# One list of graph windows shortened from eleven groups to ten, its last nodes moved to another list

## The edit

Nodes with two extra edges whose number is 49,670 or more (the last 330) are no longer put on the list of two; their edges fall to the list of the rest. The expected length of the list of two drops, so that its count of groups, computed from the sizes, is 10; the other counts stay 78 and 4. One more VectorE operation applies the condition on the node number, and the limits of the lists follow the new lengths.

```diff
--- before.py
+++ after.py
@@ -14,7 +14,8 @@
 RUN = WINDOW - STRIDE + 1
 FAR = 1 << 16
 MARGIN = 200
-SPREAD = (100, 60, 60)
+SPILL = 330
+SPREAD = (100, 60, 44)
 ONE, TWO, MANY = 1, 2, 3
 FIRST = -3
 INDEX, GATHER, SELECT, TOTAL, OUT = 3, 4, 5, 6, 7
@@ -69,12 +70,15 @@
     ONES = MORE * math.exp(-MORE / N)
     TWOS = ONES * MORE / N / 2
     REST = max(MORE - ONES - 2 * TWOS, 0)
+    SPILLED = TWOS * SPILL / N
     COUNTS = tuple(max(-(-int(n + 2 * math.sqrt(v)) // per), 1) for n, v, per in (
-        (ONES, ONES, WINDOW), (TWOS, TWOS, WINDOW), (REST, 3 * REST, STRIDE)))
+        (ONES, ONES, WINDOW), (TWOS - SPILLED, TWOS - SPILLED, WINDOW),
+        (REST + 2 * SPILLED, 3 * REST + 4 * SPILLED, STRIDE)))
     PITCH = (WINDOW, 2 * WINDOW, STRIDE)
     CAPS = tuple(n * pitch for n, pitch in zip(COUNTS, PITCH))
     BASES = tuple(sum(CAPS[:i]) for i in range(3))
-    SLOPES = tuple((cap - spread) / C for cap, spread in zip(CAPS, SPREAD))
+    BEHIND = (SPREAD[ONE - 1], SPREAD[TWO - 1], SPREAD[MANY - 1] + 2 * SPILLED)
+    SLOPES = tuple((cap - behind) / C for cap, behind in zip(CAPS, BEHIND))
     NW = sum(COUNTS)
     ROWS = LANES * -(-(sum(CAPS) + WINDOW) // LANES)
     QUOTA = 6
@@ -610,7 +614,7 @@
             v.tensor_scalar(slot_far[:, :], lane_no[:, :], float(STRIDE), float(FAR), ALU.is_ge, ALU.mult)
             for i in range(3):
                 v.tensor_scalar(limits[:, i, :], block_f[:, :], SLOPES[i],
-                                BASES[i] + CAPS[i] - 1.5 - SPREAD[i] - SLOPES[i] * (C - 1), ALU.mult, ALU.add)
+                                BASES[i] + CAPS[i] - 1.5 - BEHIND[i] - SLOPES[i] * (C - 1), ALU.mult, ALU.add)
             dve.wait_ge(s_edges, 16 * 4)
 
 
@@ -619,7 +623,9 @@
             dve.wait_ge(s_equal, 1)
             v.tensor_tensor(first_more[:, :], same_next[:, 0:C + 1], same_next[:, 1:C + 2], ALU.is_lt)
             link(v.tensor_tensor(last_more[:, :], same_next[:, 2:C + 3], same_next[:, 3:C + 4], ALU.is_gt))
-            v.tensor_tensor(first_two[:, :], first_more[:, :], last_more[:, :], ALU.mult)
+            link(v.tensor_tensor(first_two[:, :], first_more[:, :], last_more[:, :], ALU.mult))
+            v.scalar_tensor_tensor(out=first_two[:, :], in0=e_x[:, 1:C + 2], scalar=float(N - SPILL),
+                                   in1=first_two[:, :], op0=ALU.is_lt, op1=ALU.mult)
             link(v.tensor_tensor(listed[:, 0, :], first_more[:, 1:C + 1], last_more[:, 0:C], ALU.mult))
             link(v.tensor_tensor(listed[:, 1, :], first_two[:, 1:C + 1], first_two[:, 0:C], ALU.add))
             v.tensor_tensor(one_or_two[:, :], listed[:, 0, :], listed[:, 1, :], ALU.add)
```

## The program it belongs to

```python
h = _layer_norm(node_feature, gamma, beta)
summed = jax.ops.segment_sum(h[src], dst, num_segments=n)
cnt = jax.ops.segment_sum(jnp.ones((src.shape[0],), h.dtype), dst, num_segments=n)
mean = summed / jnp.maximum(cnt, 1.0)[:, None]
out = mean @ W_l.T + b_l + h @ W_r.T
out = jax.nn.relu(out)
return out + residual
# and around it:
x = _layernorm(x + layer(x, edge_index, ...), axis=-1)
```

## Where the time went without the edit

| | |
|---|---|
| median of 3 runs | 1669.88 us (1669.84 to 1670.01) |
| profiled execution | 1667.62 us, span 1665.8 us |
| PE (TensorE matmul) busy | 1612.3 us, 97% of the span |
| DVE (VectorE) busy | 1568.0 us, 94% |
| ACT (ScalarE) busy | 1251.2 us, 75% |
| POOL (GpSimd) busy | 1076.0 us, 65% |
| granted TensorE clock, mean | 0.986 of full speed |
| the chain that ended last | PE 90%, DVE 5%, ACT 2%, issue 2% |

### One profiled run, no edit

One profiled execution on the slowest core, in us unless ns is written; L12 is line 12 of the kernel. 1 busy time (PEld: TensorE's weight loads), 2 busy tenths in 40 slices (PEclk: granted clock), 3 DMA queues, 4 the chain that ended last, 5 costly groups with the idle time before them and its releaser, 6 DMA issues.

```text
span 1665.8 us, 30184 instructions
## 1 busy us (share of the span) xinstructions
PE 1612.3 (97%) x7894; PEld 1319.5 (79%) x7894; DVE 1568.0 (94%) x4200; ACT 1251.2 (75%) x2071; POOL 1076.0 (65%) x1184
## 2 busy tenths in 40 slices
PE   5999999999999999999999999999999999999984
PEld 3788888888788888888888888888888888888863
DVE  7888899999999999999999999999999999999984
ACT  3688877787878787787878777787877777787852
POOL 0556777777777777777777777777777772322242
PEclk9999999999999999999999999999999999999987
DMA  3678888888888978888888888888888887778662
GB/s 130 170 228 254 253 242 244 249 255 261 253 258 260 270 234 266 260 260 263 265 259 257 269 255 257 255 267 256 260 268 253 271 260 265 258 254 271 230 215 72
DMA packets 147557, 409.14 MB, mean 246 GB/s; under 512 B 47601, under 2 KB 47979, under 8 KB 147382
## 3 DMA queue, kind: packets, MB, share of 16 engines
q1 hardware_dynamic: 99556, 311.65, 55.8%
q0 software_dynamic: 46768, 95.52, 23.4%
q10 hardware_dynamic: 1058, 0.01, 0.0%
HBM read 181.64 MB, written 231.22 MB: 248 GB/s over the span
## 4 chain that ended last, share of the span: by engine, by line
PE 90%; DVE 5%; ACT 2%; issue 2%; DMA 0%; POOLq 0%; SPq 0%; DVEq 0%; ACTq 0%
PE pR L1358 11%; PE pR L1361 11%; PE pR L1357 11%; PE pT L1429 10%; PE pL L1361 10%; PE pL L1358 10%; PE pL L1357 10%; PE pA L1357 5%; PE pA L1358 5%; PE pA L1361 5%; PE pA L1429 2%; DVE z_T_lo L757 1%; DVE z_src L882 1%; DVE z_src L837 0%; ACT z_src L1228 0%
## 5 line engine op out<-in xcount | busy, mean ns | idle before, releaser
L509 POOL DMA_INDIRECT dense_edges<-rec_stage x504 | 612.5, 1215 | 221.4 <-issue 185.2
L1172 ACT ACTIVATE z_rows<-x_rows,xst_rs_nm 128x511 f32<-128x511 f32 x392 | 296.9, 805 | 107.8 <-DVE xst_rs_nm L724 106.8
L1357 PE MATMUL pL<-ws_hi,z_T_hi 128*128 128x512 f32 x784 | 318.6, 406 | 4.7 <-DVE ws_lo L695 4.7
L1357 PE MATMUL pR<-ws_hi,z_T_hi 128*128 128x512 f32 x784 | 317.8, 405 | 0.0
L1358 PE MATMUL pL<-ws_lo,z_T_hi 128*128 128x512 f32 x784 | 311.3, 397 | 0.0
L1358 PE MATMUL pR<-ws_lo,z_T_hi 128*128 128x512 f32 x784 | 310.3, 396 | 0.0
L1172 ACT ACTIVATE out_rows<-y_rows,yst_rs_nm 128x512 f32<-128x512 f32 x392 | 297.1, 810 | 0.0
L748 DVE BATCH_NORM_STATS2 yst_bn<-y_rows 128x6 f32<-128x512 f32 x392 | 270.4, 690 | 6.8
L753 DVE BATCH_NORM_STATS2 xst_bn<-x_rows 128x6 f32<-128x512 f32 x392 | 263.9, 673 | 1.3 <-issue 1.3
L1188 ACT ACTIVATE z_T_hi<-pT 128x1024 fp32r<-128x1024 f32 x196 | 200.1, 1021 | 84.3 <-PE pT L1429 83.7
L757 DVE TENSOR_TENSOR z_T_lo<-pT,z_T_hi 128x1024 fp32r<-128x1024 f32 x196 | 237.3, 1210 | 4.0 <-ACT z_T_hi L1188 4.0
(11 more groups left out here) (174 smaller groups left out, 2756.7 us busy)
## 6 DMA issues: line engine op xcount, KB each, us to landing
pass_b_sums<-sums SPq DMA_DIRECT2D x196, 514.0 KB
x_rows<-in_x SPq DMA_DIRECT2D x196, 512.0 KB, 5.2
result<-out_rows SPq DMA_DIRECT2D x196, 512.0 KB
dense_edges<-rec_stage POOLq DMA_INDIRECT x504
src_rows<-in_x,edge_idx POOLq DMA_INDIRECT x104, 5.4
dst_rows<-in_x,edge_idx POOLq DMA_INDIRECT x93, 4.4
dst_sums<-pass_b_sums,edge_idx POOLq DMA_INDIRECT x93, 5.3
result<-outa_rows,node_idx POOLq DMA_INDIRECT x93
```

Of the source, the lines that this page charges most:

```text
L509: pool.indirect_dma_start(out=dense[:, :], out_offset=bass.IndirectOffsetOnAxis(ap=STG[:, u, j, 3:4], axis=0), in_=STG[:, u, j, 0:3], in_o ...
L1172: return a.activation(to, rows, ACT.Identity, bias=st[4][:, slot, t:t + 1], scale=st[3][:, slot, t:t + 1])
L1357: m_.matmul(bank, chunk(hi, k), w_hi[:, k, :], start=start and k == K_ORDER[0], stop=False)
```

## Forecast, written ahead of the run

TensorE was taken to set the pace between start-up and the last rounds, VectorE at the start. 1669.88 - 4.05 + 0.72 + 0.2 = 1666.75 us, say 1666.8, 0.18% less; 8 times in 10 between 1665.8 and 1668.0.

## Measured

Run time stayed within half a per cent, down by 0.13%.

| | before | changed |
|---|---|---|
| median of 22 runs each | 1668.69 us (1666.56 to 1670.01) | 1666.11 us (1663.81 to 1668.38) |
| ratio, 95% interval | | 0.9987 [0.9981, 0.9993] |
| span of the profiled execution | 1665.8 us | 1664.3 us |
| PE / DVE busy | 1612.3 / 1568.0 us | 1610.2 / 1562.5 us |

The changed kernel is faster by 0.13%, about 2.2 to 2.6 us, within the bound of 0.2%. The general branch isn't taken.

What follows compares the result with a forecast made beforehand.

Steps and rivals of the forecast that it cites:

- within 0.2%: Whole kernel: the outcome that its time stays within 0.2% of before; chance 0.52.
- faster: Whole kernel: the outcome that its time falls by more than the 0.2% bound; chance 0.41.
- A round with a window gives way to one without: TensorE's back-to-back rounds: one round falls from 16.16 to 12.95 us, taking 3.21 us off the path.
- The window's own stall: TensorE waiting for VectorE's second-source add in a window of two: removing one such window saves 0.84 us.
- A longer stall: Rounds, once, where a window of the rest comes directly before one of two: 0.2 us allowed as added time.
- The added operation: Start, before the lists are counted: one VectorE operation over 125 x 501 adds 0.72 us, all on the path.

## Looking back

### Why the prediction's direction and range held, and where its sum was off

A window corrects 128 nodes with more edges than their self loop; a round is two steps of the first pass with at most one window in it; a window of two is one for nodes with two extra edges, and one of the rest is for nodes with more.

The main cause: one window of two fewer takes 3.21 us of work from TensorE, which sets the pace, and the added VectorE operation takes 0.71 us of it back at the start. That makes 2.5 us; measured were 1668.69 to 1666.11 us, ratio 0.9987 [0.9981, 0.9993], and 0.9985 [0.9976, 0.9994] in a second comparison. Predicted were 1666.8 us and 0.18% less, so the time fell in the range, nearer to "within 0.2%" than to "faster". That it came so near is in part luck: the sum started from 1669.88 us, the median of three runs, where 22 runs gave 1668.69, and this 1.2 us hid that the forecast gain was 0.55 us too large.

- **A round with a window gives way to one without: 3.21 us. Right.** The changed kernel's rounds take 12.95 and 16.17 us, as before, and one changed kind. The last round stayed, and the end took 77.83 us from the last step's transposes on, 77.71 before.
- **The window's own stall of 0.84 us comes off the path. On balance this step failed.** The time over 16.165 us (a round with an ordinary window), summed over all rounds with a window, was 7.40 us before and 7.42 us after. The window did take its stall with it, but the removal also moved the windows behind it against VectorE's program, and pauses of 0.2 to 0.4 us, which the prediction put at nothing, fell ahead of other windows of two. Against like rounds without a pause, three rounds before were late by about 0.8 us together, and five of the changed kernel by about 1.7 us: the 0.9 us between them took the gain back. With 128 waits put into VectorE's program, the work unchanged, other rounds were late, and the step from eleven windows to ten was worth 3.98 us in the rounds; without them it was 3.02 us. With four windows of two added, the rounds took 16.21 us more, 4.05 us each, with pauses in that number too.
- **A longer stall where a window of the rest stands directly ahead of one of two: 0.2 us. Not shown.** That round has 0.67 us over 16.165, where a window of two elsewhere begins with about 0.37. But in each trace with this pair of windows a pause disturbs the round, with VectorE's program moved too; up to its pause it then ran like a round that isn't late. Its 0.3 us are counted among the five late rounds above.
- **The added operation: 0.72 us at the start. Right for the start.** From the first operation on the edges to the places of the edges in the lists, VectorE took 10.24 us before and with ten windows and no added operation, and 10.95 us with it, alone or in the changed kernel. (Held up by the 128 waits it took 10.64 us without the operation, as TensorE's products in that stretch took 1.01 us and not 0.61.) What the operation does to the whole time isn't resolved. With it alone, the rounds took 0.46 us more in one trace; it also lengthens VectorE's recorded program by one instruction, 6,454 against 6,453. And the changed kernel's start as a whole was later by 1.53 us, in part because the transposes of the records behind it ran longer: 5.89 and 6.63 us in two executions of the changed kernel and 6.18 with the operation alone, against 5.18 us before and 5.19, 6.14, 6.31 and 6.49 in four other kernels without the operation, the last two with their start held up by the 128 waits. The ranges overlap, and whether the later start adds to them on average stays open: the operation alone measured 1.0008 [0.9999, 1.0017], which allows 0.7 us and 1.8 us.

Together: the rounds gave 3.0 to 3.2 us where 4.05 less 0.2 were forecast, and the operation took the 0.7 us that were forecast. The net is about 2.4 us where 3.1 us were forecast. The two profiled executions lie only 1.5 us apart, as the changed one lost 1.53 us at its start and not 0.7.

The pauses lie 128 recorded instructions apart in VectorE's program, 31.4 us in the stretch where windows follow back to back. The 128 added waits, recorded as 64 instructions, put other work at these places: a pause ahead of 449.44 us in the kernel before was found ahead of 468.99 us in the kernel with the waits, whose steps ran 3.63 us later: 15.9 us on in the work, half the spacing. One of the pauses, of 0.4 us, fell among the added waits themselves, where no work could delay it. And with ten windows 40 of 45 such places were followed within 2.4 us by a packet of 8,192 bytes on the queue q14, of kind "instruction", where 4 would be expected from stretches of the same length elsewhere. From these figures it is inferred that VectorE's program comes in blocks of 128 instructions and that the pauses stand where it crosses from one to the next; what it waits for there the profile doesn't name. By the Trainium skill, "Runtime: NRT & Kernel Launch", section "Instruction fetch mechanics", an engine's instructions come in blocks of 256, and crossing from one to the next is mostly hidden. The traces differ on both for VectorE: the places lie 128 recorded instructions apart with packets of 8,192 bytes, and idle time of 0.2 to 0.4 us without a recorded reason shows at 13 of those 45.

### What to carry to other kernels

A stall that shows at each unit of work can't be booked in full as the gain from one unit removed, where another engine is nearly as full as the bottleneck (VectorE here, 94%): that engine's own pauses can fall elsewhere afterwards, and here they cost 0.9 us more. Take the bottleneck's own work (3.21 us) as the gain, and the stall (0.7 to 0.8 us) as part of the width of the range. For effects of less than a microsecond, add up the lengths of the rounds in two traces instead of comparing totals, and move an engine's program by some instructions that do nothing before you ascribe a late round to the work in it. Before you call a late round the exception, look in its timeline for a pause under another name: one here was put down to the engine's own operation before it. And take the time that a forecast starts from out of as many runs as you can: three runs were 1.2 us off here.

### What the runs showed of the hardware

- VectorE paused without a recorded reason for 0.2 to 0.4 us at places that lie multiples of 128 recorded instructions apart in its program (multiples of 31.4 us between 265 and 1461 us), in the same rounds in two traces of the same kernel (612.27 and 612.95, 770.37 and 771.05, 926.27 and 926.91 us). Packets of 8,192 bytes on an instruction queue followed most of these places.
- 128 waits for a semaphore that was long set became 64 recorded instructions with two waits each, 0.098 us apart.
- The granted TensorE clock, averaged over a run, went from 0.983 to 0.987 in the 22 runs of the changed kernel, and the time with it: 1668.38 us at 0.983, a median of 1666.07 us at 0.986, and 1663.81 us in the fastest run, at 0.987. In the two traces of this kernel, which lie 1.7 us apart, the rounds took the same (1534.75 and 1534.70 us); 0.69 us of the difference lie at the start and 1.06 at the end. At the start one and the same set of 32 transposes took 5.89 us at a granted clock of 0.62 and 6.63 us at 0.54; from the last step's transposes on it was 77.83 us at 0.77 and 78.89 us at 0.75.
